# Layer 3 makes every second half from a table of first halves, and the last dense pass turns the rows that layer 2 gathers

## Chip, cores and metric

The kernel runs on one core of a Trainium2 chip. The metric is the device time of one execution in microseconds (us). One execution was also profiled; all stretches and rows below are from it. PE is the matrix engine, DVE the vector engine, ACT the scalar engine, POOL the GpSimd engine and SP the engine that issues the plain transfers.

## What is computed

Four graph layers with residual and layer norm act on x [50000, 128] with 12500 edges (src, dst):

```python
x = _layernorm(x + _L0_gnn_ref(x, edge_attr_128, src, dst, ...))
x = _layernorm(x + _L1_gnn_ref(x, edge_index, ...))       # attention over edges, batch norm
x = _layernorm(x + _L2_gnn_ref(x, edge_index, ...))
x = _layernorm(x + _L3_gnn_ref(x, edge_attr_128, edge_weight, src, dst, ...))
```

The parts that matter here:

```python
# layer 2
h_src = h[src]; edge_feats = abs(h[dst] - h_src)
new_h = concat([h_src, edge_feats]) @ W_edge.T + b_edge
s = (h + segment_sum(new_h, dst)) / maximum(cnt, 1.0)
z = concat([features, s]) @ W_lin.T + b_lin
# layer 3
msg = h[src] * edge_feat * bf * cut
node_h = segment_prod(msg, dst)
out = ssp(node_h @ W3 + b3)
```

For a node without edges, layer 2 is a dense map of its row, and layer 3 adds one constant row (`lone`) before the norm. So every node first gets its "lone" value in a dense pass over all nodes. The nodes at which edges end are computed again in an edge pass and their rows are written over by a scatter.

## The kernel before

**Tiling.** Nodes go in 98 groups of 512 (4 tiles of 128 rows; the last has 3 tiles of 112). Edges are padded to 98 tiles of 128, in 25 groups of 4 tiles (the last has 2). `run_stages` drives a node stage and an edge stage side by side in one program for each engine: one step holds one edge group and `per_step` node groups (4, or 2 in layer 3). A part is a pair (lag, body): at step k it does edge group k - lag, or at node position p node group p - lag. Each engine runs its parts in this written order; semaphores alone order the engines against each other. A new stage starts when all engines have ended the one before it.

**Tables.** `last` [50000, 256] is the output: columns 128 to 255 (the second half) are the answer, columns 0 to 127 (the first half) hold x after layer 2, from which layer 3 gathers.

**Attention** (`attention`). POOL gathers rows of both ends of each edge (L1610). PE turns them (`turn`), ACT copies them (`copies`), PE makes scores and values (`project`), ACT makes `leaks`, and DVE does `weigh`, `mix` and `divide`. PE's order is turn(k), project(k-1). In the same stage SP writes 39 blank blocks to second halves (L1595).

**Last dense pass** (`last_dense_stage`). Per node group: PE turns x and multiplies it, ACT squares for the norm, and DVE scales to the first half `y` (L1272). For 59 of the 98 groups the second half is made here too: `add` on DVE, `measure2` and `deviation2` on ACT, `scale2` on DVE. The other 39 groups (`postponed`) store the first half alone. Beside it `ahead_stage` lets POOL gather the rows of layer 2's edges (L1346) into two large buffers. It is 196 gathers, two for each edge tile.

**Layer 2 edge pass** (`layer2_ends`). Per edge group: `turn` (8 transposes), `gaps`, `edge` and `combine` on PE; `copies`, `absolute`, `take` and `scale2` on ACT; `aggregate`, `measure`, `scale` and then `measure2` and `shift_by` on DVE. POOL scatters rows of 256 values, both halves, to `last` (L2092).

**Layer 3** (`layer3_stage` beside `second_half_stage`). POOL gathers first halves for the edges (L2378, 196 gathers). DVE does `multiply`, `product_up`, `measure` and `scale`; PE `turn` and `project`; ACT `softplus` and the norm's inverse. Gather g waits for `multiply` and for `u_made` of group g-4. Node groups, 2 a step, are the 39 postponed ones: load of a first half, `add` on DVE, `measure`, `inverse` and `scale` on ACT, store. After all gathers POOL waits for the stores of these groups and then scatters the second halves of the edge nodes (L2391, 98 scatters).

Of the kernel before, what the change touches and what calls it, by code (L numbers as in the profile page):

```python
# [20 lines left out]
D = 128  # L21
# [11 lines left out]
EDGE_SLOTS = 8  # L33
SKIP = float(1 << 20)
# [175 lines left out]


def postponed(sh):

    return [g for g in range(sh["full"]) if g % 5 in (1, 3)]


def done_at_once(sh, g):

    return g + 1 - sum(later <= g for later in postponed(sh))
# [907 lines left out]
def last_dense_stage(nc, ctx, semaphore, c, sh, w, src, table):  # L1127
# [13 lines left out]
    later = set(postponed(sh))  # L1141

    def seconds(g):
        return done_at_once(sh, g)
    x = sb("x", [128, LOADS, NT, 128])
    x_t = sb("x_t", [128, 2, ROWS])
    both, u2 = sb("both", [128, 4, NT, 2 * D]), sb("u2", [128, 4, NT, 128])
    y, y2 = both[:, :, :, 0:D], both[:, :, :, D:2 * D]
    squares = sb("squares", [128, 2, NT, 128])
    power, dev, inv, power2, dev2, inv2 = (sb(k, [128, 4, NT]) for k in ("power", "dev", "inv", "power2", "dev2", "inv2"))  # L1150
    turned, summed, row_ps = [ps("turned0"), ps("turned1")], [ps(f"summed{k}") for k in range(4)], ps("row")
    x_in, stored = ([sem(f"{name}{k}") for k in range(LOADS)] for name in ("x_in", "stored"))
    (row_made, x_turned, x_t_out, sum_made, power_made, dev_made, inv_made, y_made, u2_made, power2_made, dev2_made,
     inv2_made, y2_made) = (sem(k) for k in (
         "row_made", "x_turned", "x_t_out", "sum_made", "power_made", "dev_made", "inv_made", "y_made", "u2_made",
         "power2_made", "dev2_made", "inv2_made", "y2_made"))
# [4 lines left out]
    def sync(sp):  # L1161
        def load(g, k, r, size):
            p, t = size
            if reused(g, LOADS):
                sp.wait_ge(x_turned, g - LOADS + 1)
            sp.dma_start(x[0:p, k, 0:t, :], node_rows(src, g, size)).then_inc(x_in[k], 16)

        def store(g, k, r, size):
            p, t = size
            sp.wait_ge(y_made, g + 1)  # L1170
            if g in later:
                sp.dma_start(node_rows(table, g, size)[:, :, 0:D], y[0:p, k % 4, 0:t, :]).then_inc(stored[k], 16)
            else:
                sp.wait_ge(y2_made, seconds(g))
                sp.dma_start(node_rows(table, g, size), both[0:p, k % 4, 0:t, :]).then_inc(stored[k], 16)
# [4 lines left out]
        return [(0, load), (10, store)], finish  # L1180

    def tensor(pe):
        pe.matmul(row_ps[:, :], c["onesb"][:, :], flat(w["lone_mc"][:, :, :]), start=True, stop=True) \
            .then_inc(row_made, 1)

# [23 lines left out]
    def scalar(act):  # L1209
# [7 lines left out]
        def measure(g, k, r, size):  # L1217
# [5 lines left out]
            for j in range(t):  # L1223
                last = act.activation(squares[0:p, 0, j, :], summed[s][0:p, j * 128:(j + 1) * 128], ACT.Square,
                                      accum_out=power[0:p, s, j:j + 1])
            last.then_inc(power_made, 1)

        def measure2(g, k, r, size):
            p, t = size
            s = k % 4  # L1230
            if g in later:
                return
            act.wait_ge(u2_made, seconds(g))
            if reused(g, 1):
                act.wait_ge(power2_made, seconds(g) - 1)
            for j in range(t):
                last = act.activation(squares[0:p, 1, j, :], u2[0:p, s, j, :], ACT.Square,
                                      accum_out=power2[0:p, s, j:j + 1])
            last.then_inc(power2_made, 1)
# [6 lines left out]

        def deviation2(g, k, r, size):
            p, t = size
            if g in later:
                return  # L1250
            act.wait_ge(power2_made, seconds(g))
            act.activation(dev2[0:p, k % 4, 0:t], power2[0:p, k % 4, 0:t], ACT.Sqrt, bias=c["ln_eps"][0:p, :],
                           scale=1.0 / D).then_inc(dev2_made, 1)
        return [(2, measure), (0, copy), (2, deviation), (4, measure2), (4, deviation2)], None

    def vector(dve):
        dve.wait_ge(row_made, 1)

# [5 lines left out]
        def scale(g, k, r, size):  # L1264
            p, t = size
            s = k % 4
            if reused(g, 4):
                dve.wait_ge(stored[(k + 4) % LOADS], (r * 16 if k < 4 else r * 16 + 16))
                dve.wait_ge(u2_made, seconds(g - 4))
            dve.wait_ge(inv_made, g + 1)  # L1270
            for j in range(t):
                last = dve.tensor_scalar(y[0:p, s, j, :], summed[s][0:p, j * 128:(j + 1) * 128],  # L1272
                                         inv[0:p, s, j:j + 1], None, ALU.mult)
            last.then_inc(y_made, 1)

        def add(g, k, r, size):
            p, t = size
            s = k % 4
            if g in later:
                return  # L1280
            dve.wait_ge(y_made, g + 1)
            if reused(g, 4):
                dve.wait_ge(y2_made, seconds(g - 4))
            dve.tensor_tensor(u2[0:p, s, 0:t, :], row_ps[0:p, 0:t * 128].rearrange("p (t f) -> p t f", f=D),
                              y[0:p, s, 0:t, :], ALU.add) \
                .then_inc(u2_made, 1)

        def invert2(g, k, r, size):
            p, t = size
            if g in later:  # L1290
                return
            dve.wait_ge(dev2_made, seconds(g))
# [1320 lines left out]
```

## Time and profile before

| | before |
|---|---|
| median of 3 runs (lowest, highest) | 2331.14 us (2328.64, 2332.2) |
| profiled execution, time and span | 2331.58 us, 2329.8 us |
| mean granted clock of PE, share of full | 0.817 |
| busy: PE, DVE, ACT, POOL | 57%, 72%, 59%, 59% |
| moved | 370.10 MB, mean 159 GB/s |
| chain that ended last | POOL gathers and scatters of layer 3, from 1922 us to the end |

Busy shares are means over stages that have different limits, so the rows below are taken stage by stage. Each stage begins where the one before ends.

### The profile page before, as it was taken

The numbers are of one execution on the slowest core, as the hardware profiler recorded it, in microseconds if no ns is written. First come the engines' busy times: TensorE is split into PE (matmuls) and PEld (weight loads), VectorE is DVE, ScalarE is ACT, GpSimd is POOL, SyncE is SP. The second block draws the span as 40 slices with busy tenths as digits, with TensorE's granted clock in tenths as the row PEclk, the third lists the DMA queues.
The fourth block names the chain that finished last, engine by engine and source line by source line (L and its number), as shares of the span: only waits on it lengthen the run. The fifth ranks groups of instructions, "written<-read, shape, count | busy, mean of one in ns | idle before, by whom it ended". The sixth has DMA issues, their size and how long they took to land. (4 is left out here: it accounts for less than half of the span.)

```text
span 2329.8 us, 35085 instructions
## 1 busy us (share of the span) xinstructions
PE 1320.5 (57%) x7856; PEld 1039.9 (45%) x7984; DVE 1677.1 (72%) x6097; ACT 1372.3 (59%) x4540; POOL 1380.1 (59%) x1376
## 2 busy tenths in 40 slices
PE   0289999978836565537773116666499921322200
PEld 0188888868823222236663105556466511222200
DVE  7578787759919999979997536777769954777600
ACT  0089898865524555439995218999846632677400
POOL 2677777737767787300002767777306557777776
PEclk9999999989958889769996558998899965555555
DMA  7278877856663111017774318888723316665311
GB/s 249 98 199 239 237 231 232 241 171 181 191 182 88 43 43 43 23 62 246 245 244 137 98 58 262 290 293 292 234 77 117 105 64 166 182 184 140 84 45 37
DMA packets 343813, 370.10 MB, mean 159 GB/s; under 512 B 38032, under 2 KB 253140, under 8 KB 343265
## 3 DMA queue, kind: packets, MB, share of 16 engines
q1 hardware_dynamic: 301312, 281.74, 39.0%
q0 software_dynamic: 42336, 86.55, 13.1%
q8 instruction: 56, 0.92, 0.2%
q14 instruction: 109, 0.89, 0.1%
HBM read 194.65 MB, written 177.15 MB: 160 GB/s over the span
## 5 line engine op out<-in xcount | busy, mean ns | idle before, releaser
L1949 POOL DMA_INDIRECT x<-e_y,by_end_store_at x98 | 96.8, 987 | 329.9 <-DVE e_y L694 304.3
L1072 ACT ACTIVATE d_y<-d_u,d_shift,d_norm_inv 128x128 f32<-128x128 f32 x586 | 244.0, 479 | 0.0
L2092 POOL DMA_INDIRECT last<-e_rows,by_start_store_at x98 | 106.7, 1089 | 149.8 <-ACT e_rows L2180 115.7
L670 DVE BATCH_NORM_STATS2 d_norm_stats<-d_u 128x6 f32<-128x128 f32 (+1 forms) x782 | 170.6, 281 | 6.8
L1610 POOL DMA_INDIRECT at_xa<-x,by_end_own_at x98 | 130.3, 1329 | 40.7 <-issue 29.3
L1272 DVE TENSOR_SCALAR d_both<-d_summed,d_inv 128x128 f32<-128x128 f32 x391 | 110.1, 344 | 56.4 <-DMA last<-d_both 52.7
L1092 DVE SCALAR_TENSOR_TENSOR d_u<-d_summed,d_x 128x512 f32<-128x512 f32 x196 | 132.2, 674 | 22.9 <-PE d_summed L1038 15.2
L1058 ACT ACTIVATE d_x_t<-d_turned 128x512 f32<-128x512 f32 x196 | 114.1, 582 | 50.0 <-PE d_turned L1026 49.3
L684 ACT ACTIVATE e_norm_log<-e_norm_moments,ln_eps 128x4 f32<-128x4 f32 (+1 forms) x125 | 36.4, 291 | 174.1 <-DVE e_norm_moments L678 174.1
L2404 PE MATMUL e_turned<-ident,e_message 128*128 128x128 f32 x98 | 26.8, 428 | 195.9 <-DVE e_product L2475 179.2
L1417 POOL DMA_INDIRECT x<-e_y,by_end_store_at x98 | 97.5, 995 | 64.5 <-DVE e_y L694 34.2
L1204 PE MATMUL d_summed<-w_wz,d_x_t 128*128 128x128 f32 (+1 forms) x782 | 114.8, 295 | 25.3 <-ACT d_x_t L1215 24.9
L2378 POOL DMA_INDIRECT e_xb<-last,e_other x98 | 111.0, 1132 | 29.9 <-issue 29.9
L773 POOL DMA_INDIRECT p_ea<-edge_table,by_end_idx_at x98 | 99.4, 1014 | 46.6 <-issue 46.6
L2378 POOL DMA_INDIRECT e_xa<-last,e_own x98 | 98.1, 1002 | 41.4 <-issue 29.2
L1026 PE MATMUL d_turned<-ident,d_x 128*128 128x128 f32 (+1 forms) x782 | 119.8, 277 | 4.7 <-DMA d_x<-x 3.9
L1346 POOL DMA_INDIRECT own_rows<-x,by_start_own_at x98 | 98.5, 1005 | 40.5 <-issue 29.5
L1610 POOL DMA_INDIRECT at_xb<-x,by_end_other_at x98 | 102.8, 1049 | 29.9 <-issue 29.9
L1204 PEld LDWEIGHTS d_summed<-w_wz,d_x_t 128*128 128x128 f32 (+1 forms) x782 | 115.6, 212 | 3.7
L796 POOL DMA_INDIRECT p_xs<-x,by_end_other_at x98 | 99.6, 1016 | 29.9 <-issue 29.5
L784 POOL DMA_INDIRECT p_own<-x,by_end_own_at x98 | 98.1, 1001 | 29.9 <-issue 29.6
L1346 POOL DMA_INDIRECT other_rows<-x,by_start_other_at x98 | 98.1, 1001 | 29.8 <-issue 29.8
(460 smaller groups left out, 5258.5 us busy)
## 6 DMA issues: line engine op xcount, KB each, us to landing
d_x<-x SPq DMA_DIRECT2D x291, 256.0 KB, 4.8
x<-d_y SPq DMA_DIRECT2D x194, 256.0 KB, 2.9
last<-d_both SPq DMA_DIRECT2D x58, 512.0 KB
last<-at_blank SPq DMA_DIRECT2D x39, 256.0 KB, 4.4
last<-d_both SPq DMA_DIRECT2D x39, 256.0 KB
h_h<-last SPq DMA_DIRECT2D x39, 256.0 KB, 4.8
last<-h_u SPq DMA_DIRECT2D x39, 256.0 KB
edge_table<-so_table SPq DMA_DIRECT2D x2, 3234.0 KB
```

What stands on the lines that cost most here:

```text
L670: last = dve.bn_stats(nm["stats"][0:p, s, j, :], rows[:, j, :])
L796: pool.indirect_dma_start(out=xs[:, k, j, :], out_offset=None, in_=t["x"], in_offset=bass.IndirectOffsetOnAxis(ap=o["other_at"][:, g * GT ...
L1026: last = pe.transpose(bank[:, j * 128:j * 128 + p], x[0:p, k, j, :], c["ident"][0:p, 0:p])
L1058: act.activation(view(x_t[:, k % 2, :], p, t), view(turned[k % banks], p, t), ACT.Copy).then_inc(x_t_out, 1)
L1072: last = act.activation(y[0:p, s, j, 0:128], u[0:p, s, j, :], ACT.Identity, scale=norm["inv"][0:p, s, j:j + 1], bias=shift[0:p, s, j:j + 1])
L1092: dve.scalar_tensor_tensor(flat(u[0:p, k % 4, 0:t, :]), summed[k % banks][0:p, 0:t * 128], 0.0, flat(x[0:p, k, 0:t, :]), ALU.max, ALU.add) ...
L1204: last = pe.matmul(bank[0:p, j * 128:(j + 1) * 128], x_t[:, k % 2, j * 128:j * 128 + p], w["wz"][:, :], start=False, stop=True, skip_group ...
L1272: last = dve.tensor_scalar(y[0:p, s, j, :], summed[s][0:p, j * 128:(j + 1) * 128], inv[0:p, s, j:j + 1], None, ALU.mult)
L1346: pool.indirect_dma_start(out=to[:, at], out_offset=None, in_=t["x2"], in_offset=bass.IndirectOffsetOnAxis(ap=numbers[:, g * GT + j:g * GT ...
L1610: pool.indirect_dma_start(out=to[:, k, j, :], out_offset=None, in_=t["x1"], in_offset=bass.IndirectOffsetOnAxis(ap=numbers[:, g * GT + j:g ...
L2092: pool.indirect_dma_start(out=t["last"], out_offset=bass.IndirectOffsetOnAxis(ap=o["store_at"][:, g * GT + j:g * GT + j + 1], axis=0), in_ ...
L2378: pool.indirect_dma_start(out=to[:, k, j, :], out_offset=None, in_=halves, in_offset=bass.IndirectOffsetOnAxis(ap=numbers[:, g * GT + j:g ...
```

## The change

Four things change.

1. A new table `h` [50000, 128] holds all first halves. The last dense pass and layer 2's scatter write to it instead of to `last`; layer 3 gathers from it. No second half is made in the last dense pass or in layer 2's edge pass.
2. In layer 3 all 98 node groups get their second half, 4 a step. The constant row and the loaded rows are summed by two matmuls into one of 6 PSUM banks; ACT squares them there; ACT scales every fourth group, DVE the other three. POOL waits for all 98 stores before it scatters.
3. The gathered rows of layer 2 are turned during the last dense pass: PE turns them in two batches of 4 transposes a step into one bank, ACT copies the first, DVE the second. `layer2_ends` loses `turn` and `copies`.
4. In attention the 39 blank stores are gone, PE's order is project(k-1), turn(k), and ACT does `leaks` ahead of `copies`.

```diff
-def ahead_stage(nc, semaphore, sh, t, o, own, other):
+def ahead_stage(nc, ctx, semaphore, c, sh, t, o, own_t, other_t):
...
             if reused(g, 4):
                 pool.wait_ge(gathered[k], r * 32 * GT)
+                pool.wait_ge(own_turned, g - 3)
+                pool.wait_ge(other_turned, g - 3)
...
+        def turn_own(g, k, r, tiles):
+            pe.wait_ge(gathered[k], r * 32 * GT + 32 * tiles)
+            if reused(g, 1):
+                pe.wait_ge(other_out, g)
+            for j in range(tiles):
+                last = pe.transpose(turned[:, j * 128:(j + 1) * 128], own[:, k, j, :], c["ident"][:, :])
+            last.then_inc(own_turned, 1)
...
+        return [(2, turn_own, 0), (2, turn_other, 2)], None
...
+            act.activation(own_t[:, g * GE:g * GE + tiles * 128], turned[:, 0:tiles * 128], ACT.Copy).then_inc(own_out, 1)
+        return [(2, copy_own, 1)], None
...
+            dve.tensor_copy(other_t[:, g * GE:g * GE + tiles * 128], turned[:, 0:tiles * 128]).then_inc(other_out, 1)
+        return [(2, copy_other, 3)], None
...
-        return [(2, measure), (0, copy), (2, deviation), (4, measure2), (4, deviation2)], None
+        return [(2, measure), (0, copy), (2, deviation)], None
...
-        return [(3, invert), (5, invert2), (3, scale), (5, scale2), (3, add)], None
+        return [(3, invert), (3, scale)], None
...
-                edge_rings(pe, sh, (0, turn), (1, project))
+                edge_rings(pe, sh, (1, project), (0, turn))
...
-                edge_rings(act, sh, (0, copies), (1, leaks), (3, logs), (3, invert), (2, exps), (0, masks), (5, square))
+                edge_rings(act, sh, (1, leaks), (0, copies), (3, logs), (3, invert), (2, exps), (0, masks), (5, square))
...
-                edge_rings(pe, sh, (0, turn), (1, gaps), (2, edge), (3, combine), unrolled=True)
+                edge_rings(pe, sh, (0, gaps), (1, edge), (2, combine), unrolled=True)
...
-                edge_rings(dve, sh, (3, aggregate), (5, scale), (5, measure2), (6, shift_by), (4, measure))
+                edge_rings(dve, sh, (3, aggregate), (5, scale), (4, measure))
...
+            sp.dma_start(h[0:p, slot, 0:t, :], node_rows(src, i, size)).then_inc(h_in[slot], 16)
...
+            pe.matmul(bank[0:p, 0:t * D], c["onesb"][:, 0:p], flat(w["lone_mc"][:, 0:t, :]), start=True, stop=False,
+                      skip_group_check=True)
+            pe.matmul(bank[0:p, 0:t * D], c["ident"][0:p, 0:p], flat(h[0:p, slot, 0:t, :]), start=False, stop=True,
+                      skip_group_check=True).then_inc(u2_made, 1)
+        return [(7, add)], None
...
+        return [(4, measure), (5, inverse), (6, scale_fourth)], None
...
+        return [(11, scale_rest)], None
...
-        pool.wait_ge(doubled, 3)
...
+            pool.wait_ge(doubled, 1)
+            for k in range(SECOND_SLOTS):
+                pool.wait_ge(second_stored[k], 16 * len(range(k, sh["full"] + (sh["tail_t"] > 0), SECOND_SLOTS)))
```

DVE, one step of layer 3 before (`h_u` is the postponed group's sum, the names with `e_` are the edge group's):

```order
L2457 TENSOR_TENSOR e_message<-e_xb,e_factor 128x512
L2467 TENSOR_TENSOR e_times<-e_turned,e_joined 128x512
L2470 TENSOR_TENSOR e_restart<-e_turned,e_times 128x512
L2475 SCALAR_TENSOR_TENSOR e_product<-e_times,e_product,e_restart 128x512
L2314 TENSOR_TENSOR h_u<-h_row,h_h 128x512
L2485 SCALAR_TENSOR_TENSOR e_z<-e_out_ps,e_logged 128x512
L2490 TENSOR_TENSOR e_u<-e_z,e_xa 128x512
L670 BN_STATS e_norm_stats<-e_u 128x6 x4
L678 BN_AGGR e_norm_moments<-e_norm_stats 128x2 x4
L694 TENSOR_SCALAR e_y<-e_u,e_norm_moments,e_norm_inv 128x128 x4
L2314 TENSOR_TENSOR h_u<-h_row,h_h 128x512
```

The same place after, with the changed kernel's line numbers (`h_bank` is the PSUM bank, `h_y` the second half):

```order
L2387 TENSOR_TENSOR e_message<-e_xb,e_factor 128x512
L2397 TENSOR_TENSOR e_times<-e_turned,e_joined 128x512
L2400 TENSOR_TENSOR e_restart<-e_turned,e_times 128x512
L2405 SCALAR_TENSOR_TENSOR e_product<-e_times,e_product,e_restart 128x512
L2243 TENSOR_SCALAR h_y<-h_bank,h_inv 128x128 x4
L2415 SCALAR_TENSOR_TENSOR e_z<-e_out_ps,e_logged 128x512
L2420 TENSOR_TENSOR e_u<-e_z,e_xa 128x512
L662 BN_STATS e_norm_stats<-e_u 128x6 x4
L670 BN_AGGR e_norm_moments<-e_norm_stats 128x2 x4
L686 TENSOR_SCALAR e_y<-e_u,e_norm_moments,e_norm_inv 128x128 x4
L2243 TENSOR_SCALAR h_y<-h_bank,h_inv 128x128 x8
```

Two sums of 128x512 have become three scalings of four tiles each; one stands between `product_up` and `measure`, two at the step's end.

PE, one step of layer 3 before:

```order
L2404 MATMUL e_turned<-ident,e_message 128x128 x4
L2412 MATMUL e_out_ps<-w_l3b_m,onesb 128x512
L2416 MATMUL e_out_ps<-w_l3w,e_product 128x128 x4
L2404 MATMUL e_turned<-ident,e_message 128x128 x4
L2412 MATMUL e_out_ps<-w_l3b_m,onesb 128x512
```

And after, with the matmuls of four node groups behind the edge group's own:

```order
L2336 MATMUL e_turned<-ident,e_message 128x128 x4
L2344 MATMUL e_out_ps<-w_l3b_m,onesb 128x512
L2348 MATMUL e_out_ps<-w_l3w,e_product 128x128 x4
L2192 MATMUL h_bank<-w_lone_mc,onesb 128x512
L2194 MATMUL h_bank<-h_h,ident 128x512
L2192 MATMUL h_bank<-w_lone_mc,onesb 128x512
L2194 MATMUL h_bank<-h_h,ident 128x512
L2192 MATMUL h_bank<-w_lone_mc,onesb 128x512
L2194 MATMUL h_bank<-h_h,ident 128x512
L2192 MATMUL h_bank<-w_lone_mc,onesb 128x512
L2194 MATMUL h_bank<-h_h,ident 128x512
```

PE did nothing for node groups before; now it has eight matmuls of 512 columns a step, four of them float32.

PE, one step of the layer 2 edge pass before, from the last matmul of a `combine` on (names `e_turned_a`, `e_turned_b` are the transposes of the gathered rows):

```order
L2147 MATMUL e_out_ps<-w_w2l_b,e_mean 128x128
L2110 MATMUL e_turned_a<-ident,own_rows 128x128
L2111 MATMUL e_turned_b<-ident,other_rows 128x128
L2110 MATMUL e_turned_a<-ident,own_rows 128x128
L2111 MATMUL e_turned_b<-ident,other_rows 128x128
L2110 MATMUL e_turned_a<-ident,own_rows 128x128
L2111 MATMUL e_turned_b<-ident,other_rows 128x128
L2110 MATMUL e_turned_a<-ident,own_rows 128x128
L2111 MATMUL e_turned_b<-ident,other_rows 128x128
L2119 MATMUL e_gap_ps<-e_xa_t,w_w2n_t 128x512
L2120 MATMUL e_gap_ps<-e_xb_t,w_w2n_neg 128x512
L2128 MATMUL e_new_ps<-e_xb_t,w_wne 128x512
```

And after (`own_t`, `other_t` are the buffers that the last dense pass filled):

```order
L2074 MATMUL e_out_ps<-w_w2l_r,own_t 128x128
L2076 MATMUL e_out_ps<-w_w2l_b,e_mean 128x128
L2048 MATMUL e_gap_ps<-own_t,w_w2n_t 128x512
L2049 MATMUL e_gap_ps<-other_t,w_w2n_neg 128x512
L2057 MATMUL e_new_ps<-other_t,w_wne 128x512
L2058 MATMUL e_new_ps<-e_gap,w_w2e_b 128x512
L2062 MATMUL e_own_ps<-own_t,w_w2n_t 128x512
L2070 MATMUL e_out_ps<-w_b2l_m,onesb 128x512
```

The eight transposes between `combine` and `gaps` are gone; the rest has kept its order.

## Rows read from the trace of the kernel before

**Rows 1.** Busy time by stretch: PE, PEld, DVE, ACT, POOL, clock, DMA share, GB/s
```profile
700.00:1000.00 300.00, 168.92 (x420) 79.53 (x420) 286.15 (x440) 155.17 (x307) 208.46 (x172) 0.82 0.17 45
...
1398.00:1655.00 257.00, 168.07 (x1152) 150.18 (x1176) 184.03 (x742) 230.96 (x1350) 196.53 (x196) 0.90 0.87 283
...
1714.00:1883.00 169.00, 157.51 (x754) 102.26 (x763) 157.07 (x550) 96.41 (x251) 87.84 (x80) 0.98 0.32 98
...
1922.00:2191.00 269.00, 73.40 (x288) 60.45 (x295) 173.51 (x424) 158.41 (x655) 209.13 (x196) 0.55 0.59 160
...
1920.00:1940.00 20.00, 1.70 (x5) 0.82 (x5) 1.75 (x6) 1.28 (x1) 13.64 (x14) 0.50 0.84 230
```

**Rows 2.** Timeline of the attention stage's start: start us, length, engine, work
```profile
694.67 0.59 ACT L1654 ACTIVATE at_xb_t<-at_turned_b 128x512 f32<-128x512 f32 x1
...
702.51 0.37 PE L1623 MATMUL at_turned_a<-ident,at_xa 128*128 128x128 f32 x1 [3.17 <-DMA at_xb<-x,by_end_other_at]
...
709.08 0.69 DVE L1713 TENSOR_TENSOR at_logit<-at_score,at_logit 128x512 f32<-128x512 f32 x1 [4.03 <-ACT at_own L1676]
```

**Rows 3.** Gathers of the last dense stage, and the two stage changes around it
```profile
L1346 POOL DMA_INDIRECT other_rows<-x,by_start_other_at x98: 993/1000/1080, 1399.5 to 1653.1; - x98
...
1398.17 1.05 POOL L1346 DMA_INDIRECT own_rows<-x,by_start_own_at  x1 [10.93 <-POOLq L75]
...
1689.59 0.42 PE L2110 MATMUL e_turned_a<-ident,own_rows 128*128 128x128 f32 x1 [13.46 <-PEq L75]
```

**Rows 4.** Timeline of the layer 2 edge stage: its start, one step, its end
```profile
1694.43 1.78 PE L2119 MATMUL e_gap_ps<-e_xa_t,w_w2n_t 128*128 128x512 f32 x2
...
1804.78 0.27 PE L2110 MATMUL e_turned_a<-ident,own_rows 128*128 128x128 f32 x1
...
1805.65 1.02 PE L2119 MATMUL e_gap_ps<-e_xa_t,w_w2n_t 128*128 128x512 f32 x2
...
1812.32 0.27 PE L2110 MATMUL e_turned_a<-ident,own_rows 128*128 128x128 f32 x1
...
1810.21 0.69 DVE L2228 TENSOR_TENSOR e_rows<-e_lone_ps,e_rows 128x512 f32<-128x512 f32 x1
...
1812.30 0.88 DVE L670 BATCH_NORM_STATS2 e_norm_stats<-e_out_ps 128x6 f32<-128x128 f32 x4
...
1882.60 0.72 DVE L2198 TENSOR_TENSOR_SCAN e_seg_sum<-e_joined,e_seg_sum,e_new_h 128x256 f32<-128x256 bf16 x1
...
1909.58 0.99 POOL L2092 DMA_INDIRECT last<-e_rows,by_start_store_at  x1 [0.30 <-DMA last<-e_rows,by_start_store_at]
```

**Rows 5.** Layer 3: gathers and scatters (by line), one step, the last multiply
```profile
L2378 POOL DMA_INDIRECT e_xb<-last,e_other x98: 996/1000/1624, 1923.7 to 2189.9; - x98
...
L2391 POOL DMA_INDIRECT last<-e_y,e_store x98: 983/985/1210, 2191.2 to 2317.0; - x98
...
2065.59 0.69 DVE L2457 TENSOR_TENSOR e_message<-e_xb,e_factor 128x512 f32<-128x512 f32 x1 [2.74 <-DMA e_xb<-last,e_other]
...
2068.84 0.67 DVE L2314 TENSOR_TENSOR h_u<-h_row,h_h 128x512 f32<-128x512 f32 x1
...
2069.07 1.08 PE L2404 MATMUL e_turned<-ident,e_message 128*128 128x128 f32 x4 [7.65 <-DVE e_product L2475]
...
2072.58 0.60 ACT L2430 ACTIVATE e_size<-e_out_ps 128x512 f32<-128x512 f32 x1 [3.16 <-PE e_out_ps L2416]
...
2193.74 0.42 DVE L2457 TENSOR_TENSOR e_message<-e_xb,e_factor 128x256 f32<-128x256 f32 x1
```

**Rows 6.** Timeline rows that price the work added in layer 3
```profile
2074.50 0.29 ACT L2289 ACTIVATE h_squares<-h_u 128x128 f32<-128x128 f32 x1
...
2076.09 1.26 ACT L2303 ACTIVATE h_u<-h_u,h_inv 128x128 f32<-128x128 f32 x4
...
1502.69 1.13 DVE L1272 TENSOR_SCALAR d_both<-d_summed,d_inv 128x128 f32<-128x128 f32 x4 [1.19 <-DMA last<-d_both]
...
871.76 1.81 PE L1632 MATMUL at_score<-at_xb_t,w_ws 128*128 128x512 f32 x2
```

More of the change, by code:

```diff
@@ L1223, in measure @@
             for j in range(t):
-                last = act.activation(squares[0:p, 0, j, :], summed[s][0:p, j * 128:(j + 1) * 128], ACT.Square,
+                last = act.activation(squares[0:p, j, :], summed[s][0:p, j * 128:(j + 1) * 128], ACT.Square,
                                       accum_out=power[0:p, s, j:j + 1])
             last.then_inc(power_made, 1)
[L1228 to L1239, printed above, removed]
         def deviation(g, k, r, size):
@@ L2127, in edge @@
                         pe.wait_ge(new_out, g)
-                    pe.matmul(new_ps[:, 0:n], w["wne"][:, :], xb_t[:, k, 0:n], start=True, stop=False)
+                    pe.matmul(new_ps[:, 0:n], w["wne"][:, :], xb_t[:, columns(g, tiles)], start=True, stop=False)
                     pe.matmul(new_ps[:, 0:n], w["w2e_b"][:, :], gap[:, k % 2, 0:n], start=False, stop=True) \
@@ L2132, in edge @@
                         pe.wait_ge(num_made, g)
-                    pe.matmul(own_ps[:, 0:n], w["w2n_t"][:, :], xa_t[:, k, 0:n], start=True, stop=True) \
+                    pe.matmul(own_ps[:, 0:n], w["w2n_t"][:, :], xa_t[:, columns(g, tiles)], start=True, stop=True) \
                         .then_inc(own_made, 1)
@@ L2268, in store @@
         def store(i, k, r, size):
-            sp.wait_ge(y2_made, i + 1)
-            sp.dma_start(node_rows(table, later[i], full)[:, :, D:2 * D], u2[:, i % (2 * LOADS), :, :]).then_inc(stored[k], 16)
+            p, t = size
+            slot = i % SECOND_SLOTS
+            scaled(sp, i)
+            sp.dma_start(node_rows(table, i, size)[:, :, D:2 * D], y2[0:p, slot, 0:t, :]).then_inc(stored[slot], 16)
         def finish():
-            for k in range(LOADS):
-                sp.wait_ge(stored[k], 16 * len(range(k, len(later), LOADS)))
@@ L2296, in inverse @@
             act.wait_ge(log_made, i + 1)
-            act.activation(inv[:, s, :], log[:, s, :], ACT.Exp, scale=-0.5).then_inc(inv_made, 1)
-        def scale(i, k, r, size):
-            s = i % 4
-            act.wait_ge(inv_made, i + 1)
-            for j in range(NT):
-                last = act.activation(u2[:, i % (2 * LOADS), j, :], u2[:, i % (2 * LOADS), j, :], ACT.Copy, scale=inv[:, s, j:j + 1])
-            last.then_inc(y2_made, 1)
-        return [(1, measure), (2, inverse), (3, scale)], None
@@ new lines, in scale_fourth @@
+        def scale_fourth(i, k, r, size):
+            if i % 4:
+                return
+            p, t = size
+            slot = i % SECOND_SLOTS
+            if i >= SECOND_SLOTS:
+                act.wait_ge(stored[slot], 16 * (i // SECOND_SLOTS))
+            act.wait_ge(inv_made, i + 1)
+            for j in range(t):
+                last = act.activation(y2[0:p, slot, j, :], banks[i % SECOND_BANKS][0:p, j * D:(j + 1) * D], ACT.Copy,
+                                      scale=inv[0:p, k, j:j + 1])
+            last.then_inc(first_made, 1)
@@ L2341, in layer3_stage @@
     halves = t["last"].rearrange("n (h f) -> (n h) f", h=2)
-    own, other, store = (sb(k, [128, sh["et"]], I32) for k in ("own", "other", "store"))
+    store = sb("store", [128, sh["et"]], I32)
     doubled = sem("doubled")
```

295 lines of the change are left out of this document (112 added, 183 removed).

## Prediction, made before the changed kernel ran

> **What bounds the kernel now.** I read the busy time by stretch first [rows 1], then the start, one step and the end of each touched stage, since the limits differ.
>
> - Attention: DVE is busy for 286 of 300 us [rows 1]. What ends its idle time is only the start: its second `weigh` begins at 709.08 us, after a wait for ACT [rows 2].
> - Last dense pass: ACT is busiest (231 of 257 us), DMA moves 283 GB/s at a share of 0.87 [rows 1]. POOL's gathers run beside it without a wait, 1398.2 to 1654.1 us, 1.30 us each [rows 3]. The stage outlives them: layer 2's first matmul starts at 1689.59 [rows 3].
> - Layer 2 edge pass: PE (158 of 169 us) and DVE (157) are both nearly full, at a clock of 0.98 [rows 1]. A step lasts 7.54 us, from 1804.78 to 1812.32 [rows 4].
> - Layer 3: POOL's gathers set the pace, 1922.4 to 2190.9 us for 24.5 full groups, 10.96 us a step; the scatters follow at once at 2191.2 [rows 5]. DVE waits 2.74 us a step for gathered rows [rows 5], ACT is busy for 158 of 269 us, and PE stands at a granted clock of 0.55, almost its lower level of 1.2 GHz [rows 1].
>
> So work taken out of the last dense pass and layer 2 should pay, and what is put into layer 3 is hidden only up to 10.96 us a step. Behind the last gather nothing hides it, since the scatters now wait for all 98 stores.
>
> **The change part by part.** The sum is made against the profiled 2331.58 us (0.44 above the median of 2331.14).
>
> *Attention.* PE used to do project(1) only behind turn(2), which waited for the third gather group until 702.51; from there `weigh` took until 709.08 [rows 2]. Of these 6.6 us, 1.7 are eight transposes at the half clock (at full clock eight take 0.87, from 1804.78 to 1805.65 [rows 4]); 4.9 are left. In the new order project(1) follows the copies of group 1, which end at 695.26 [rows 2]. So `weigh` of group 1 starts at 700.2, 8.9 us sooner, and DVE, full from there, should carry that to the stage's end. Against it, the turns of a step now stand behind value matmuls that wait for DVE. I take -8, and -12 to 0 for the range. The blank stores hid nothing and nothing waited for them: 0.
>
> *Last dense pass.* Removed are 59 second halves, on ACT, DVE and DMA. Added on PE are 196 transposes, on ACT and DVE one 128x512 copy a step each. Bytes: 25.6 MB in, 25.6 out and 12.8 gathered are 64 MB, 226 us at the 283 GB/s that the stage reached, against 257 us of gathers. So the gathers set the end. They stop at 1654.1; their turns add 5 us, hidden by the stage change, in which POOL alone stood for 10.93 us between its last transfer and its next [rows 3]. Layer 2 starts at 1665.0 in place of 1689.6: -25. If node groups are slower than the gathers, some of that stays: 0 to +10 for the range. New waits: PE stands at `turn_own` until a gather has landed, and the matmuls of four node groups are queued behind it, with ACT and DVE behind those; that locks the node groups to the gathers' 10.4 us a step, no slower. The gathers in turn wait for the turns of group g-4, which are due over one step earlier.
>
> *Layer 2.* On DVE `measure2` goes, 2.09 us a step (1810.21 to 1812.30) [rows 4], leaving 5.4. On PE 0.87 us of transposes go (1804.78 to 1805.65) [rows 4], which leaves 6.67 with PE's waits; it was idle about 7% of the stretch [rows 1], so 6.2 at least. PE is then alone the bound; I take 6.4, and 6.2 to 7.0. That is 1.14 less for each of 24 steps: -27. The head loses two blocks of transposes with their copies, 1689.59 to 1694.43 [rows 4], less a wait for `absolute`: -4. At the end, last scan to last scatter took 28 us (1882.60 to 1910.57) [rows 4]; without `measure2`, its inverse and `scale2` I count 9 us to the last `y`, then 7 of scatters: -12. Together -43, and -55 to -27 for the range.
>
> *Layer 3, a step.* DVE: 10.96 less the idle 2.74 and 1.56 sums of 0.67 us [rows 5] is 7.2; three scalings of four tiles at 1.05 to 1.13 [rows 6] make it 10.4. ACT: `softplus` 1.92 (2072.58 to 2074.50), per node group 1.59 for squares, Ln and Exp (2074.50 to 2076.09) times four, 1.26 for one scaling [rows 5, 6], 0.4 for the edge norm: 10.0 at most. DMA: two 1 MB transfers, gathers, factors and flags are 2.95 MB, 268 GB/s against 274 that 230 at a share of 0.84 come to [rows 1]. PE: a float32 product of 512 columns takes 0.86 us at full clock (half of the 1.7 at half clock) [rows 6] and the constant row 0.2; four are 4.3, and the group's own 1.9 make 6.2, or 12.3 at half clock. Everything fits, closely.
>
> What may not fit is the chain through all engines. From `multiply` to `softplus` a step took 6.99 us (2065.59 to 2072.58), of which PE at half clock had 3.5 (from 2069.07) [rows 5]. Then come `softplus` 1.92, one node group 1.59, and the DVE scaling that now ends the step, 1.1: 11.6 us at half clock, 9.9 at full. At half clock 25 steps cost 16 us, less some 3 us by which a gather is ahead of `u_made`: +13. At full clock the gathers hide it: 0. With PE over half busy I expect mostly full clock, as in attention, where PE was busy at 169 of 300 us and was granted 0.82 [rows 1]: +5.
>
> That PE starts every step cold is a rival below, since the row of attention speaks for a mixture. The Trainium skill, page "TensorE: Matmul & The Clock Gate", section "HAM oscillation", says that a PE which has to wait in each round can fall back in the wait and begin the next round at the lower clock. By that rule the term is +13, by the row +5.
>
> *Layer 3, the end.* Before, second halves were long done when the gathers ended. Now node group i is scaled at DVE position i+11, so 97 stands in step 27, and the last gather is used in step 24. Counted from that `multiply` (2193.74, 2.5 us behind the first scatter [rows 5]): `softplus` of step 23 begins some 6.5 us later and ACT has still 10 squares, 11 pairs of Ln and Exp, 3 scalings, two `softplus` and three norms, 24.5 us; a store's issue and landing are about 4. That is 35 us, or 37.5 behind 2191.2; squares read from PSUM may be a little shorter. I take +35, and 28 to 42. The scatters stay 127 us.
>
> *Layer 3, the start.* POOL no longer waits for DVE's doubled numbers: -1.
>
> **Sum:** -8 - 25 - 43 + 5 + 35 - 1 = -37, so 2331.6 - 37 = 2294.6. I forecast **2294 us**, with a range of its own of 2280 to 2311.
>
> **The rivals.**
>
> *PE starts every step of layer 3 cold.* At full clock its 6.2 us of work leave 4.8 us of waiting a step, more than the 3.17 us after which its turn at 702.51 came [rows 2]. Then the chain takes 11.6 us a step: +13 in place of +5, 2302.
>
> *PE stays at half clock in layer 3.* For it: the stage ran at 0.55 [rows 1]. At half clock PE's chain is 3.5 us and then 8.5 for four groups, 12.0 to 12.3 us a step. Against it: PE would then be busy nearly all the time, and stretches in which it was (1714 to 1883 [rows 1]) got full clock. It costs 25 x 1.2 = 30 in place of 5: 2319.
>
> *Layer 2 keeps near its pace.* If another loop than PE's work (`num_made`, the inverse, one bank each) holds 7.0 us, the gain there falls by 14: 2308.
>
> *More is gained.* Layer 3 keeps 10.96 us a step, ACT's reads from PSUM are quicker than from SBUF, the end costs 28, and layer 2 reaches 6.2: -5 - 7 - 5, 2277.
>
> *Slower than before: transfers bound layer 3.* It must move 25.6 + 25.6 + 12.8 + 6.4 + 3.2 = 73.7 MB before the scatters. At 274 GB/s that is 269 us, hidden; at the 230 of its first stretch [rows 1] 320 us, +12 on my 308. Stores of 512-byte pieces might be worse. It decides from 210 GB/s down: 351 us, 2337 and above. Against it: the last dense pass moved 283 GB/s [rows 1].
>
> *No change.* The sum of the gains would have to be met by the end and the step together, about 2331; only both of the first rivals with a late end reach it.
>
> **How the numbers follow.** Forecast 40%, cold starts 20%, half clock 13%, layer 2's pace 9%, more gained 10%, transfers 4%, no change 4%. The first two with layer 2's rival lie in 2280 to 2311, about 70%; the range must reach half clock on one side: 2270 to 2324 leaves out the slow case and the outer tails. Within 0.2% (2326.5 to 2335.8), about what a measurement tells from no change: 5%. Faster 90%, slower 5%.
>
> **What would show it.** In the changed profile: DVE's second `weigh` near 700 us; layer 2's first matmul near 1656 (1665 less 8), its step 6.2 to 6.7 us with PE full; layer 3's gathers over about 274 us; 30 to 38 us between POOL's last gather and first scatter, ended by a store; PE's clock in layer 3 above 0.75. It goes wrong if gathers in layer 3 wait for `u_made` for much more than 5 us in all, or if attention gives its 9 us back in its steps.

## The result and the profile after

| | before | after |
|---|---|---|
| median (lowest, highest), 4 runs each | 2330.68 us (2328.64, 2332.2) | 2313.11 us (2310.71, 2317.13) |
| profiled execution, span | 2329.8 us | 2312.2 us |
| mean granted clock of PE | 0.817 | 0.835 |

The ratio is 0.9932, with a 95% interval of 0.992 to 0.9944. The change gains 17.6 us, and not the 37 that were forecast. The time lies in the range given, 2270 to 2324, but not in the forecast's own narrower range of 2280 to 2311.

Where the time went, from mark to mark in the two profiled executions:

| stretch | before | after | change | forecast |
|---|---|---|---|---|
| start to the last dense pass's first gather | 1398.2 | 1394.3 | -3.9 | -8 |
| from there to layer 2's first matmul | 291.4 | 263.8 | -27.6 | -25 |
| from there to layer 3's first gather | 232.8 | 184.8 | -48.0 | -43 and -1 |
| from there to the first scatter of layer 3 | 268.8 | 331.5 | +62.7 | +40 |
| from there to the end | 138.6 | 137.7 | -0.9 | 0 |

All stages ahead of layer 3 together gave 79.5 us (77 were forecast). Layer 3 took back 62.7 of it, 23 more than forecast.

The busy time by stretch of the changed kernel (columns as in [rows 1]):

```profile
700.00:1000.00 300.00, 174.21 (x410) 80.89 (x410) 283.11 (x437) 151.31 (x310) 205.71 (x172) 0.79 0.15 38
1398.00:1655.00 257.00, 197.24 (x1438) 186.64 (x1460) 140.68 (x514) 185.45 (x1004) 192.21 (x193) 0.89 0.77 247
1662.00:1826.00 164.00, 152.46 (x651) 93.07 (x663) 127.53 (x369) 41.71 (x100) 97.12 (x94) 0.98 0.31 89
1870.00:2110.00 240.00, 161.34 (x489) 93.31 (x500) 191.67 (x568) 173.63 (x932) 175.54 (x164) 0.78 0.80 234
2128.00:2172.00 44.00, 24.39 (x70) 12.79 (x69) 35.02 (x117) 35.68 (x204) 0.00 (x0) 0.79 0.48 142
```

In layer 3 (1870 to 2110 us) no engine is full. DVE is busy for 80%, ACT for 72% and DMA for 80%, so no engine's busy share explains a step that got longer. After the last gather (2128 to 2172) POOL does nothing at all.

Layer 2's first matmuls, and one of its steps on PE, from the timeline (start us, length, engine, work). The first two rows answer to PE's 1689.59 in [rows 3], the others to [rows 4]:

```profile
1651.95 0.69 PE L1295 MATMUL ah_turned<-ident,ah_other 128*128 128x128 f32 x2 [0.47 <-ACT own_t L1302]
...
1658.13 2.05 PE L2048 MATMUL e_gap_ps<-own_t,w_w2n_t 128*128 128x512 f32 x2 [5.49 <-PEq L77]
...
1739.56 1.02 PE L2062 MATMUL e_own_ps<-own_t,w_w2n_t 128*128 128x512 f32 x2
...
1745.85 1.02 PE L2062 MATMUL e_own_ps<-own_t,w_w2n_t 128*128 128x512 f32 x2
...
1752.15 1.02 PE L2062 MATMUL e_own_ps<-own_t,w_w2n_t 128*128 128x512 f32 x2
```

The same matmul comes every 6.29 us, with 6.4 forecast, and PE is busy for 152 of 164 us.

Layer 3's multiplications on DVE (duration min/median/max in ns, first and last start), first of the changed kernel:

```profile
L2387 DVE TENSOR_TENSOR e_message<-e_xb,e_factor x25: 411/681/731, 1858.5 to 2140.1; 128x512 f32<-128x512 f32 x24, 128x256 f32<-128x256 f32 x1
```

and the same of the kernel before, a row that the prediction did not have:

```profile
L2457 DVE TENSOR_TENSOR e_message<-e_xb,e_factor x25: 420/697/756, 1937.5 to 2193.7; 128x512 f32<-128x512 f32 x24, 128x256 f32<-128x256 f32 x1
```

There are 24 steps between the first and the last. They took 256.2 us, 10.67 each, and take 281.6 now, 11.73 each: +25.4 us. From the stage's first gather to the first multiplication it is 15.1 us before and 15.5 after: +0.4. From the last multiplication to the first scatter it was -2.5 us (2191.2 against 2193.7) and is now 2174.5 - 2140.1 = 34.4: +36.9. These three are the 62.7.

The +25.4 shows on POOL in two parts. The gathers' stretch, from the first to the last start of `e_xb`, grew by 16.1 us, from 266.2 (1923.7 to 2189.9) to 282.3. Before, no gather waited for `u_made`; now POOL stands 20.5 us ahead of gathers that wait for it (the 0.30 us between any two gathers included), 19.9 of them here (us in total, times, longest):

```profile
POOL e_xa L2309 <- DVE e_u L2420: 19.9, 18, 1.1
```

The rest is that the last multiplication now starts 13.5 us behind the last gather's start, where it started 3.8 us behind it.

One step of layer 3 in the changed kernel, from the timeline:

```profile
1984.55 0.68 DVE L2387 TENSOR_TENSOR e_message<-e_xb,e_factor 128x512 f32<-128x512 f32 x1
...
1986.59 1.28 DVE L2405 TENSOR_TENSOR_SCAN e_product<-e_times,e_product,e_restart 128x512 f32<-128x512 f32 x1
...
1987.80 1.10 DVE L2243 TENSOR_SCALAR h_y<-h_bank,h_inv 128x128 f32<-128x128 f32 x4
...
1988.03 0.63 PE L2336 MATMUL e_turned<-ident,e_message 128*128 128x128 f32 x4 [2.50 <-DVE e_product L2405]
...
1988.81 0.68 DVE L2415 SCALAR_TENSOR_TENSOR e_z<-e_out_ps,e_logged 128x512 f32<-128x512 f32 x1
...
1989.64 0.59 PE L2344 MATMUL e_out_ps<-w_l3b_m,onesb 128*128 128x512 bf16 x1 [0.99 <-DVE e_z L2415]
...
1990.02 1.92 PE L2348 MATMUL e_out_ps<-w_l3w,e_product 128*128 128x128 f32 x8
...
1991.97 0.60 ACT L2362 ACTIVATE e_size<-e_out_ps 128x512 f32<-128x512 f32 x1 [2.76 <-PE e_out_ps L2348]
...
1995.54 1.13 DVE L2243 TENSOR_SCALAR h_y<-h_bank,h_inv 128x128 f32<-128x128 f32 x4 [1.84 <-ACT h_inv L2217]
...
1996.58 0.68 DVE L2387 TENSOR_TENSOR e_message<-e_xb,e_factor 128x512 f32<-128x512 f32 x1
...
2000.05 1.09 PE L2336 MATMUL e_turned<-ident,e_message 128*128 128x128 f32 x4 [3.38 <-DVE e_product L2405]
```

Read it as a ring through three engines: multiplication, scan, a scaling, `z`, PE's `project`, ACT's softplus (behind which the squares and the inverse of a node group stand), the last scaling, next multiplication. This step takes 12.03 us. Two things in it are dear. `project` waits 0.99 us for `z`, which stands behind a scaling of a node group. And its four float32 matmuls (x8 in the row) take 1.92 us, the half-clock time. The four transposes ahead of them took 0.63 us, the full-clock time (1.09 at half clock, as in the next step, at 2000.05), so here the clock fell between the transposes and `project`, in PE's wait for `z`.

The end of the gathers on POOL, where before the first scatter followed at once [rows 5]:

```profile
2126.56 0.99 POOL L2309 DMA_INDIRECT e_xb<-h,by_end_other_at  x1 [0.30 <-issue]
2174.46 1.03 POOL L2323 DMA_INDIRECT last<-e_y,e_store  x1 [46.91 <-DMA last<-h_y]
```

### The profile page after: what moved, and what is told of

It reads as the page before. It is cut to its first block and busy times, and to the rows that moved or that the text cites. A ratio compares the mean times of both kernels' runs of the same rounds, so it can differ in the third digit from the quotient of the medians.

```text
span 2312.2 us, 35245 instructions
## 1 busy us (share of the span) xinstructions
PE 1445.2 (63%) x8142; PEld 1095.8 (47%) x8275; DVE 1611.9 (70%) x5772; ACT 1280.5 (55%) x4370; POOL 1368.0 (59%) x1376
## 5 line engine op out<-in xcount | busy, mean ns | idle before, releaser
L2031 POOL DMA_INDIRECT h<-e_y,by_start_store_at x98 | 101.8, 1039 | 81.1 <-issue 43.0
L2309 POOL DMA_INDIRECT e_xa<-h,by_end_own_at x98 | 109.3, 1115 | 55.1 <-issue 35.2
L2323 POOL DMA_INDIRECT last<-e_y,e_store x98 | 96.4, 983 | 76.4 <-DMA last<-h_y 46.9
L1556 POOL DMA_INDIRECT at_xa<-x,by_end_own_at x98 | 117.3, 1197 | 40.7 <-issue 29.2
L1277 POOL DMA_INDIRECT ah_own<-x,by_start_own_at x98 | 97.7, 997 | 40.5 <-issue 29.6
L2194 PE MATMUL h_bank<-h_h,ident 128*128 128x512 f32 x196 | 117.8, 687 | 2.3 <-issue 2.2
L2309 POOL DMA_INDIRECT e_xb<-h,by_end_other_at x98 | 99.9, 1020 | 31.4 <-issue 30.8
L1226 DVE TENSOR_SCALAR d_y<-d_summed,d_inv 128x128 f32<-128x128 f32 x391 | 110.1, 344 | 9.9
L1030 PE MATMUL d_summed<-w_scaled,d_x_t 128*128 128x128 f32 (+1 forms) x782 | 105.1, 278 | 18.7 <-DVE d_u L1084 18.4
L1277 POOL DMA_INDIRECT ah_other<-x,by_start_other_at x98 | 97.6, 996 | 29.9 <-issue 29.9
```

Source lines behind the costliest of these rows:

```text
L1226: last = dve.tensor_scalar(y[0:p, k, j, :], summed[s][0:p, j * 128:(j + 1) * 128], inv[0:p, s, j:j + 1], None, ALU.mult)
L1277: pool.indirect_dma_start(out=to[:, k, j, :], out_offset=None, in_=t["x2"], in_offset=bass.IndirectOffsetOnAxis(ap=numbers[:, g * GT + j:g ...
L1556: pool.indirect_dma_start(out=to[:, k, j, :], out_offset=None, in_=t["x1"], in_offset=bass.IndirectOffsetOnAxis(ap=numbers[:, g * GT + j:g ...
L2194: pe.matmul(bank[0:p, 0:t * D], c["ident"][0:p, 0:p], flat(h[0:p, slot, 0:t, :]), start=False, stop=True, skip_group_check=True).then_inc( ...
L2309: pool.indirect_dma_start(out=to[:, k, j, :], out_offset=None, in_=t["h"], in_offset=bass.IndirectOffsetOnAxis(ap=numbers[:, g * GT + j:g ...
L2323: pool.indirect_dma_start(out=halves, out_offset=bass.IndirectOffsetOnAxis(ap=store[:, at:at + 1], axis=0), in_=y[:, at, :], in_offset=Non ...
```

## The experiments

Each run has its ratio to the kernel before, with a 95% interval. The change itself stands at 0.9932. A step of layer 3 is always the last less the first start of the 25 multiplications, divided by 24.

**e1_attention_back** and **e8_turn_between: attention's orders.**

```diff
# e1
-                edge_rings(pe, sh, (1, project), (0, turn))
+                edge_rings(pe, sh, (0, turn), (1, project))
-                edge_rings(act, sh, (1, leaks), (0, copies), (3, logs),
+                edge_rings(act, sh, (0, copies), (1, leaks), (3, logs),
# e8: project cut in two ahead of the value matmuls
-                edge_rings(pe, sh, (1, project), (0, turn))
+                edge_rings(pe, sh, (1, scores), (0, turn), (1, values))
```

> The changed kernel with attention's two orders as before (PE turn(k), project(k-1); ACT copies ahead of leaks); the blank stores stay out. Theory: the new orders start DVE 11 us sooner, and 8 us of it are given back in waits of DVE for ACT's Ln of `whole`, because `copies` now waits for a turn that stands behind value matmuls which wait for DVE. So the orders are worth 3 us: 2316. Rival: the 3 us come from the blank stores that are gone, not from the orders: 2313, no difference.

> The changed kernel with PE's attention work in the order scores(k-1), turn(k), values(k-1): the turn no longer stands behind value matmuls that wait for DVE. Theory: the copies and with them ACT's Ln of `whole` are not late any more, DVE's 8 us of waits in its steps go, and the 11 us earlier start stay: 8 less than the change, 2305. Rival (the start was given back by something else, as the wait for gathers): 2313.

Measured: e1 2315.52 us, 0.9942 (0.992 to 0.9963). e8 2308.40 us, 0.9917 (0.99 to 0.9934). The intervals overlap with the change's, so it is the profiles that decide. From the stage's first gather to DVE's last reductions it is 337.4 us before, 336.1 in e1, 334.1 in the change and 328.2 in e8. DVE's waits, in the changed kernel (engine and line waited for: us in total, times, longest):

```profile
DVE at_weighted L1724 <- ACT at_whole L1641: 8.0, 9, 1.8
DVE at_logit L1657 <- ACT at_own L1622: 3.4, 1, 3.4
...
PE at_value L1587 <- DVE at_mine L1711: 75.5, 22, 5.2
```

and in e8:

```profile
DVE at_logit L1660 <- ACT at_own L1625: 3.8, 2, 3.4
...
DVE at_weighted L1727 <- ACT at_whole L1644: 1.5, 2, 0.8
```

In the change DVE starts 11 us sooner and loses 8 us again, in nine waits for ACT's Ln of `whole`. ACT is late since `copies` waits for a turn that stands behind PE's wait for `mine`. With the turn between scores and values the waits fall to 1.5 us (0.8 in e1, with the old order), and the early start stays. So in e8 the first theory holds, if not in full: the stage gains 5.9 us and the median 4.7, where 8 were expected. For e1 the stage is 2.0 us longer than in the change; the medians alone can't tell the theory's 3 us from the rival's 0.

**e2_sum_first: z ahead of the scaling.** DVE does the edge group's `measure` at position 0 of a step and not 1.

```diff
-        return [(0, multiply, 0), (1, product_up, 0), (2, measure, 1), (3, scale, 1)], None
+        return [(0, multiply, 0), (1, product_up, 0), (2, measure, 0), (3, scale, 1)], None
```

> Layer 3, DVE `measure` at position 0 of a step, ahead of the first scaling, so that z follows the scan at once. Theory (the loop): PE's `project` starts 1.77 us behind the end of the scan, of which 1.1 are the scaling that stands ahead of z; then project can start when the turns are done, some 0.7 us sooner, and the step falls from 11.73 to about 11.0: 24 x 0.7 = 17 less, 2296. Rival (clock or busy time of DVE or ACT sets the step): no change, 2313.

Measured: 2297.15 us, 0.986 (0.9836 to 0.9884), a step of 10.98 us. The forecast of the ring's theory was met to a microsecond. The same place in its timeline:

```profile
1991.09 1.28 DVE L2405 TENSOR_TENSOR_SCAN e_product<-e_times,e_product,e_restart 128x512 f32<-128x512 f32 x1
1992.29 0.67 DVE L2415 SCALAR_TENSOR_TENSOR e_z<-e_out_ps,e_logged 128x512 f32<-128x512 f32 x1
...
1992.52 0.63 PE L2336 MATMUL e_turned<-ident,e_message 128*128 128x128 f32 x4 [2.34 <-DVE e_product L2405]
1993.10 0.38 PE L2344 MATMUL e_out_ps<-w_l3b_m,onesb 128*128 128x512 bf16 x1
1993.32 1.05 PE L2348 MATMUL e_out_ps<-w_l3w,e_product 128*128 128x128 f32 x8
```

PE does not wait for `z` any more, and POOL does not wait for `u_made` any more. This step is also at full clock, but it is an exception: of the 18 `project` blocks between 1900 and 2100 us it is the only one at 1.05 us, and 13 take 1.89 to 1.92. The mean clock from 1870 to 2110 us is 0.79, against 0.78 in the change. So the gain is that of the order and not of the clock.

**e3_softplus_later.** ACT does the softplus ahead of the third node group of a step.

```diff
-        return [(0, softplus, 0), (1, inverse, 1)], None
+        return [(0, softplus, 2), (1, inverse, 2)], None
```

> Layer 3, ACT does the softplus and the edge norm's inverse in the middle of a step (before the third node group) instead of at its start, so that the two inverses that DVE's last scalings of a step need do not stand behind `project`. Theory (the loop): the chain multiply, scan, project, softplus, squares, inverse, scaling is cut, and the step falls from 11.73 us to the 10.7 of the gathers: 24 x 1.05 = 25 less, 2288, or 2292 if the end grows by a node group. Rival (PE's clock alone, with the same chain for z): the step stays above 11.4, 2305 or more. Rival (busy time of ACT): no change.

Measured: 2306.79 us, 0.9901 (0.9881 to 0.9921), a step of 11.20 us. It gained 6 to 7 us where 25 were expected. The time is in the range of the first rival, but the step is below that rival's 11.4. The 24 steps gave 12.9 us and the end took 2.3 of them; the profiled execution also came to layer 3 5.7 us later, in stages that this edit leaves alone. The waits from 1870 to 2110 us say why the step is not 10.7:

```profile
ACT h_squares L2205 <- PE h_bank L2194: 50.4, 20, 6.7
...
PE e_out_ps L2344 <- DVE e_z L2415: 35.6, 19, 2.7
```

The old ring is cut, but another closes. The scaling ahead of `z` now waits for its inverse (1.41 us in the step at 1989), PE waits 1.9 us a step for `z`, with `project` and the node groups' sums behind it, and ACT's squares wait for those sums.

**e4_warm.** Three more bf16 matmuls into each node group's bank, written over by its own two, so that PE has work in its waits.

```diff
+            for _ in range(3):
+                pe.matmul(bank[0:p, 0:t * D], c["onesb"][:, 0:p], flat(w["lone_mc"][:, 0:t, :]), start=True, stop=True,
+                          skip_group_check=True)
             pe.matmul(bank[0:p, 0:t * D], c["onesb"][:, 0:p], flat(w["lone_mc"][:, 0:t, :]), start=True, stop=False,
```

> Layer 3, three more bf16 matmuls of 512 columns into each node group's bank ahead of its two (their values are written over, so the output is the same). PE gets 12 x 0.2 = 2.6 us more work a step at full clock, in stretches in which it waits 3.5 us. Theory (the clock is a term of the loop): the granted clock rises from 0.75 to over 0.9, project takes 1.0 us less, and the step falls to 10.7 to 11.0: 2290 to 2297. Rival (PE is cold at project since it has just waited for the scan, whatever it did before): project stays at 1.9 us and the step does not fall: 2313, or up to +20 where the added matmuls run at half clock and are in the way.

Measured: 2298.24 us, 0.9867 (0.9847 to 0.9887), a step of 11.04 us. The granted clock from 1870 to 2110 us rises from 0.78 to 0.93, and `project`:

```profile
1985.02 1.05 PE L2351 MATMUL e_out_ps<-w_l3w,e_product 128*128 128x128 f32 x8
...
1996.02 1.05 PE L2351 MATMUL e_out_ps<-w_l3w,e_product 128*128 128x128 f32 x8
...
2007.02 1.05 PE L2351 MATMUL e_out_ps<-w_l3w,e_product 128*128 128x128 f32 x8
```

A step is 11.0 us where `project` is at full clock, which it is in 12 of the 18 blocks between 1900 and 2100 us. More work for PE made the kernel 15 us faster, so the clock was a term of the ring.

**e5_both_moved** (e2 and e3) and **e6_sum_first_warm** (e2 and e4).

> Layer 3 with both moves: DVE's `measure` ahead of the first scaling, and ACT's softplus and edge inverse ahead of the third node group. With the softplus moved alone the step was 11.20 us, and PE stood 1.8 us a step for z, which stood behind a scaling that now waited for its inverse; the node groups' squares then waited 50 us for PE's sums. Theory (the loop): with both moves nothing of the chain is left but its parts that overlap, and the step is that of the gathers, 10.7 us: 2288 to 2291, at least 5 below the 2297 of the sum first alone. Rival: the gathers already set the step at 10.98 when z comes first: 2297.

> Layer 3, z first and the three added matmuls of each node group. Each alone took 15 us off. Theory: both shorten one loop, which already is near the gathers' 10.7 to 10.9 us a step, so that together they give hardly more than one: 2290 to 2296. Rival (they act on different limits and add up): 2282.

Measured: e5 2293.09 us, 0.9856 (0.9839 to 0.9872), e6 2289.39 us, 0.984 (0.9823 to 0.9856). Their steps are 11.00 and 10.74 us. For e5 the time is between the two expectations, and its interval overlaps with that of e2. Its layer 3 decides for the rival: the step did not fall to 10.7, and from the first `e_xb` gather to the first scatter e5 takes 310.9 us where e2 takes 310.4, so the later softplus gave nothing on top. In e6 that stretch is 303.5; the two remedies, 15 and 16 us alone, give 24 together, as expected of one ring near a floor. The floor is seen on POOL: the stretch of the `e_xb` gathers, 282.3 us in the change, is 266.2 in e2, 268.6 in e5 and 262.8 in e6, against 266.2 before. In e5 DVE waits 29.4 us for gathered rows again.

**e7_lead: node groups 16 positions ahead** (on e2). Those positions are done ahead of step 0.

```diff
-                g = k * per_step + i - lag
+                g = k * per_step + i + lead - lag
...
+    for p in range(lead):
+        for lag, body in node_parts:
+            g = p - lag
+            if 0 <= g < nodes:
+                body(g, g % LOADS, g // LOADS, (128, NT) if g < sh["full"] else (sh["tail_p"], sh["tail_t"]))
...
-                       unrolled=True)
+                       unrolled=True, lead=16)
```

> Layer 3, z first, and the node groups 16 positions (4 steps) further on in every step: those of the first 16 positions are done before step 0, in the time in which DVE, PE and ACT wait for the first gathered rows (PE did its first node group 31 us into the stage). Theory (the end is the lag of the node groups): the last scaling stands in step 23 and not 27, all stores have landed some 5 us behind the last gather and not 44, so 33 us less than the 2297 of z first alone: 2262 to 2266. Rival (bytes: the same 74 MB must pass before the scatters, now in 280 us, at over 260 GB/s): the gathers get slower and give back 15 or more: 2280.

Measured: 2266.99 us, 0.9733 (0.9717 to 0.975), 30 us below e2 (31 to 35 were expected). POOL at the end of its gathers:

```profile
2117.31 0.99 POOL L2314 DMA_INDIRECT e_xb<-h,by_end_other_at  x1 [0.30 <-issue]
2127.90 1.20 POOL L2328 DMA_INDIRECT last<-e_y,e_store  x1 [9.59 <-DMA last<-h_y]
```

So the end was a lag. It was no want of bytes: DMA moved 273 GB/s from 1870 to 2100 us (248 in e2), and the gathers took 268.3 us.

**e10_turn_in_layer2: layer 2 turns its rows itself again.** The change with the old `ahead_stage`, `turn` and `copies`.

```diff
-                edge_rings(pe, sh, (0, gaps), (1, edge), (2, combine), unrolled=True)
+                edge_rings(pe, sh, (0, turn), (1, gaps), (2, edge), (3, combine), unrolled=True)
...
-                           (1, absolute), (2, take))
+                           (0, copies), (1, absolute), (2, take))
```

> The changed kernel with the gathered rows turned in layer 2's edge pass again (eight transposes and two copies a step, the last dense pass only gathers); the second halves stay in layer 3. Theory (PE is the bound of layer 2, at 6.29 us a step now without a gap): the transposes' 0.87 us come back in every step, 24 x 0.9 = 21, and the head's 4 to 5: 2338, slower than the kernel before. Rival (the second half's DVE work, 2.1 us a step, was what held layer 2 at 7.5): the step stays below 6.7, 2323 or less.

Measured: 2337.30 us, 1.0036 (1.0022 to 1.005), slower than before. PE is busy for all of the 116 us from 1714 to 1830, and its step is 7.17 us:

```profile
1744.86 1.02 PE L2040 MATMUL e_own_ps<-e_xa_t,w_w2n_t 128*128 128x512 f32 x2
1752.03 1.02 PE L2040 MATMUL e_own_ps<-e_xa_t,w_w2n_t 128*128 128x512 f32 x2
```

That is 0.88 us more than 6.29, and the step before was 7.54 [rows 4]. So PE's work sets the step, and the theory holds. Moving the turns is worth 24 us, and without it the other parts of the change would have made the kernel slower.

**e9_all, e11_lead20 and e12_no_warm: together.** e9 is e2, e3, e4, e7 and e8 in one. e11 is e9 with a lead of 20. e12 is e11 without the added matmuls.

> All that gained, together: z first and softplus later in layer 3, the three added matmuls, node groups 16 positions ahead, and attention's turn between scores and values. Theory: layer 3's step is that of the gathers in all of them (10.75 to 11.0 us), so warm and softplus add little to the lead's 2267, some 5 us; attention adds 5 to 8. 2254 to 2258. Rival (with the lead, DMA at 273 GB/s already sets the step): attention's 5 alone, 2262.

> The same with the node groups 20 positions ahead. With 16 POOL still waited 9.6 us for the last stores behind its last gather. Theory (the end is a lag): one step less, so about 8 us less than with 16. Rival (the prologue gets longer than the wait for the first rows, and the bytes must pass anyway): no difference.

> The fastest version so far (node groups 20 positions ahead) without the three added matmuls of each node group. Theory (the clock was a term only of the loop, and the loop is cut): the step stays at 10.4 to 10.6 us with PE at about 0.75 to 0.8 of its clock, within 5 us of 2249.6. Rival (the cold start of each step is still on the path): the step goes to 10.8 or more, 2259 or above.

Measured: e9 2255.32 us, 0.9684 (0.9668 to 0.97). e11 2249.59 us, 0.9665 (0.9648 to 0.9682). e12 2247.96 us, 0.9647 (0.9631 to 0.9663). e9 and e12 are where they were expected. e11 is 5.7 us below e9, where 8 were expected: with a lead of 20 POOL no longer waits for stores, against 7.5 us with 16. The steps are 10.78, 10.40 and 10.53 us. Those of e11 and e12 are short partly because the first multiplication comes later, 21.5 and 19.7 us behind the first `e_xb` gather (14.2 in e2); the gathers themselves take 266.0 and 267.2 us. In e12 `project` is mostly at half clock again:

```profile
2022.39 1.92 PE L2356 MATMUL e_out_ps<-w_l3w,e_product 128*128 128x128 f32 x8 [0.22 <-issue]
2033.57 1.92 PE L2356 MATMUL e_out_ps<-w_l3w,e_product 128*128 128x128 f32 x8
2044.53 1.92 PE L2356 MATMUL e_out_ps<-w_l3w,e_product 128*128 128x128 f32 x8 [0.22 <-issue]
```

It costs nothing now: the mean clock from 1870 to 2100 us is 0.80 against e11's 0.92, and the time is the same. e12 has the lowest median, 82 us below the kernel before and 65 below the change, but its interval overlaps with that of e11, so the two are not told apart.

## Why the prediction was too low, point by point

- **Attention, -8.** Wrong in size: 3.9 us, of which 0.8 lay ahead of the stage's first gather (668.05 us before, 667.23 after). The start came as foreseen (`weigh` of group 1 at 697.4 us, 700.2 was forecast). The prediction named what goes against it, turns that "stand behind value matmuls that wait for DVE", and gave it nothing in its value of -8. It cost 8 us of DVE's waits (the waits above, and e8).
- **Last dense pass, -25.** Right: -27.6. The gathers set the end: none of them waited for a turn.
- **Layer 2, -43.** Right: -47 to the last scatter. The step is 6.29 us with PE full, and e10 shows that it is PE's work that counts: with the turns back, PE was busy without a gap.
- **Layer 3, the end, +35.** Right where it was counted: 35 us were worked out from the last multiplication, and it took 34.4. Measured from the kernel before it is +36.9, where the working had 37.5. e7 shows that the lag is the cause.
- **Layer 3, a step, +5.** This is the step that failed: it is +25.4. Three errors stand in it, all to one side. First, the chain was worked out at 11.6 us at half clock and is 12.03 in the step shown. The 0.43 missing are a new wait: the prediction let `project` follow the turns as before, but `z`, which frees its bank, stands behind a scaling of 1.10 us that took the place of a sum of 0.67. Second, the chain was set against 10.96 us, the gathers' whole stretch over 24.5 groups, where multiplication to multiplication took 10.67, and 3 us were taken off for slack. At 11.73 us that way of counting gives 16, which is what the gathers' own stretch lost (16.1), and the rows give 24 x 1.06 = 25.4. The slack saved nothing, since the end is counted from the last multiplication, and that fell 9.7 us further behind the last gather. The prediction had named the sign: gathers that wait for `u_made` for much more than 5 us, and it came to 20.5 in all. Third, the clock: mostly full clock was chosen, with a cold start as a rival at 20%. Of the 17 `project` blocks between 1900 and 2100 us 14 took 1.91 or 1.92 us, the half-clock time (1.05 at full clock in e4), although the mean clock from 1870 to 2110 us was 0.78, above the 0.75 that I had named as a sign. What the working took for the rest of the ring, 1.92 for the softplus, 1.59 for a node group and 1.1 for the scaling, came true within 0.1 us.

The Trainium skill, page "TensorE: Matmul & The Clock Gate", section "HAM oscillation", has a PE that waits in every round start the next one cold. The trace agrees in part. A step's first matmuls behind the wait for the scan are the four transposes, and they took 1.09 us, the half-clock time, in 6 of the 17 steps, but 0.63 or 0.69 in 11; in 8 of these 11 the clock was down only when `project` ran, behind the second wait of the step, for `z`. Of the prediction's two prices the rule's +13 was nearer than the row's +5, but the rival of a PE that starts every step cold came true in 6 of the 17 steps only. The row of attention (0.82 with PE half busy) was a poor guide, since a mean clock does not tell at which matmuls the lower clock falls.

With +25.4 in place of +5 and -4 in place of -8 the sum is -37 + 20 + 4 = -13. The better results in the last dense pass and layer 2 (3 and 4 us) make it -20, and the end's 2 us make it -18, where 17.6 were measured.

## What to carry to other kernels

When filler work is put into the waits of a loop that runs through several engines, walk the ring once around in the new order of every engine and add up, even if every engine's busy share leaves room. Here taking away the scaling ahead of `z` won 16 us, keeping PE mostly at full clock 15, and both together 24. Measure a step on the instruction that closes the ring (last less first start, divided by the rounds), not as the stretch of another queue, and look how late its first start is. Work that must be done before a last phase is better moved ahead into the wait at the stage's start than left to trail: the lead of 16 positions won 30 us.

## What the runs showed of the chip

- A PE with a mean granted clock of 0.78 can be at the lower level at just those matmuls that the ring waits for: `project` took 1.91 or 1.92 us in 14 of 17 steps, in 8 of them behind transposes that had still run at full clock. Extra matmuls whose values are written over (from 1870 to 2100 us, PE busy for 186 us and not 155) brought it to 1.05 us in 12 of 18 steps. Once the ring was cut (e12), the half clock cost no time that the runs can show.
- Where POOL hardly waited for another engine, the stretch of the layer 3 gathers did not depend on the other traffic in these runs: 266.2 us with 160 GB/s in all [rows 1], 266.0 us in e11, where DMA moved 287 GB/s at a share of 0.94 (1850 to 2080 us), and 262.8 to 268.6 in the others.
